# Layer 1's node table made inside layer 0's edge loop, in a four-layer graph network

### What is the reference?

```python
x = _layernorm(x + _L0_gnn_ref(x, node_vec1, edge_attr_16, edge_attr_4, src, dst, ...), axis=-1)
x = _layernorm(x + _L1_gnn_ref(x, edge_index, edge_attr_4, node_vec1, ...), axis=-1)
x = _layernorm(x + _L2_gnn_ref(x, node_vec1, edge_attr_4, edge_attr_8, ...), axis=-1)
x = _layernorm(x + _L3_gnn_ref(x, node_vec1, src, dst, edge_attr_4, edge_attr_10, ...), axis=-1)
# layer 1, per edge, all of it linear in the node's row:
xj = node_features[col]
m0 = s @ Wm_ss * dist * INV8 + jnp.einsum('eui,ei->eu', v, r_vec) @ Wm_vv * (INV_SQRT3 * INV_SQRT32)
m1 = (s @ Wm_sv)[:, :, None] * r_vec[:, None, :] * INV8 + jnp.einsum('eui,uw->ewi', v, Wm_vs) * dist[:, :, None] * INV_SQRT32
m0 = m0 + s @ Lm_s * INV8
m1 = m1 + jnp.einsum('eui,uw->ewi', v, Lm_v) * INV_SQRT32
```

### Which lines change?

One constant. Layer 0 joins layer 2 in `HEADS`.

```diff
 EARLY = NB - U
-HEADS = (2,)
+HEADS = (0, 2)
```

### Where does the old version spend its time?

One profiled execution on the slowest core, in us unless ns is written; L12 is line 12 of the kernel. 1 busy time (PEld: TensorE's weight loads), 2 busy tenths in 40 slices (PEclk: granted clock), 3 DMA queues, 4 the chain that ended last, 5 costly groups with the idle time before them and its releaser, 6 DMA issues.

```text
span 5372.8 us, 113845 instructions
## 1 busy us (share of the span) xinstructions
PE 4207.8 (78%) x22938; PEld 2549.7 (47%) x22939; DVE 2846.2 (53%) x8004; ACT 2025.4 (38%) x6652; POOL 3390.2 (63%) x3399
## 2 busy tenths in 40 slices
PE   3888888878666666658888877888888878888888
PEld 2444444444455555546666653334344344444554
DVE  5465666653333333336666664555555545555554
ACT  1333333333222222235555552344444433444443
POOL 0777777752777777732233334777777657777776
PEclk8889888988877777789999987898888889999999
DMA  2222222222222222233333312222222222232222
GB/s 75 71 71 71 71 72 71 71 64 98 79 80 79 79 79 79 79 103 94 97 96 96 94 49 56 69 71 71 71 71 71 66 55 71 72 73 72 72 73 69
DMA packets 317442, 406.13 MB, mean 76 GB/s; under 512 B 124984, under 2 KB 228136, under 8 KB 317240
## 3 DMA queue, kind: packets, MB, share of 16 engines
q0 software_dynamic: 156288, 267.35, 18.9%
q1 hardware_dynamic: 155542, 135.00, 9.2%
q10 hardware_dynamic: 5538, 3.00, 0.3%
HBM read 319.26 MB, written 85.77 MB: 75 GB/s over the span
## 4 chain that ended last, share of the span: by engine, by line
POOL 18%; issue 15%; PE 8%; DMA 7%; DVE 3%; DVEq 2%; SPq 1%; ACT 1%; POOLq 1%; ACTq 0%
POOL gathered L641 14%; DMA gathered<-msgs 4%; DMA idx_slot<-in_src_t 3%; POOL aggT L679 2%; POOL aggT L672 2%; PE ps L1253 1%; PE ps L1084 1%; PE ps L1066 1%; PE ps L1284 1%; PE ps L1241 1%; PE ps L1077 1%; PE ps L1028 1%; PE ps L1058 0%; DVEq L339 0%; DVEq L343 0%
## 5 line engine op out<-in xcount | busy, mean ns | idle before, releaser
L641 POOL DMA_INDIRECT gathered<-table,idx_slot x2448 | 2338.5, 955 | 1011.9 <-issue 990.2
L886 ACT ACTIVATE ebuf<-ps,mask_k 128x96 f32<-128x96 f32 (+1 forms) x3030 | 752.8, 340 | 988.7 <-PE ps L1077 969.4
L623 POOL DMA_INDIRECT msgs<-gathered,idx_slot x808 | 788.2, 976 | 362.8 <-issue 177.7
L1084 PE MATMUL ps<-ebuf 128*128 128x448 f32 (+1 forms) x1512 | 816.5, 624 | 212.4 <-DVE ebuf L1759 99.1
L1783 DVE TENSOR_TENSOR ebuf<-ps,gathered 128x256 f32<-128x256 f32 x606 | 257.1, 424 | 1027.9 <-POOLq L639 922.4
L1066 PE MATMUL ps<-w,hidT 64*128 64x192 f32 (+1 forms) x4872 | 724.4, 361 | 5.6 <-ACT hidT L758 5.0
L1066 PEld LDWEIGHTS ps<-w,hidT 64*128 64x128 f32 (+1 forms) x4872 | 539.7, 197 | 348.0 <-issue 262.8
L1788 DVE TENSOR_TENSOR ebuf<-ps,gathered 128x384 f32<-128x384 f32 x1212 | 613.7, 548 | 0.0
L1077 PE MATMUL ps<-ebuf 128*32 128x320 f32 x4848 | 460.2, 452 | 181.0 <-DVE ebuf L1793 180.5
L1058 PE MATMUL ps<-attr,w 128*128 128x256 f32 (+1 forms) x1224 | 520.8, 509 | 37.6 <-DMA attr<-in_a8T 15.6
L672 POOL TENSOR_TENSOR aggT<-x_all,conv_all 128x1024 f32 x75 | 142.1, 1923 | 588.5 <-DVEq L1570 579.5
(11 more groups left out here) (341 smaller groups left out, 5415.0 us busy)
## 6 DMA issues: line engine op xcount, KB each, us to landing
gathered<-msgs SPq DMA_DIRECT2D x244, 322.0 KB, 3.1
gathered<-table,idx_slot POOLq DMA_INDIRECT x2448
ebuf<-table SPq DMA_DIRECT2D x202, 75.0 KB
msgs<-gathered,idx_slot POOLq DMA_INDIRECT x808, 2.4
table<-ebuf SPq DMA_DIRECT2D x25, 400.0 KB, 2.3
attr<-in_a16T SPq DMA_DIRECT2D x408, 16.0 KB
attr<-in_a8T SPq DMA_DIRECT2D x408, 8.0 KB
table<-row_out SPq DMA_DIRECT2D x75, 80.0 KB, 1.6
```

What stands on the lines that cost most here:

```text
L623: pool.indirect_dma_start(msgs[:, :], bass.IndirectOffsetOnAxis(ap=idx_slot[:, s0:s0 + 1], axis=0), gathered[:, h, j, :], None).then_inc(q ...
L641: pool.indirect_dma_start(gathered[:, h, j, 0:D], None, table[l][:, :], bass.IndirectOffsetOnAxis(ap=idx_slot[:, h * BT + j:h * BT + j + 1 ...
L886: last = nc.scalar.activation(stage[:, a, c1:c1 + V * m].rearrange("p (m c) -> p m c", c=V), win_chunks[:, c0:c0 + step * (m - 1) + 1:step ...
L1084: mm(ps_node[:, 0:wagg], s2[:, a, :], stage[:, a, 0:wagg], start=False, stop=False)\
```

### How fast was the old version?

| what | value |
|---|---|
| median of 3 runs | 5363.39 us (5355.65 to 5367.04) |
| profiled execution, own time | 5376.01 us |
| its span | 5372.8 us |
| mean granted clock of TensorE | 0.884 |
| busy PE / DVE / ACT / POOL | 4207.8 / 2846.2 / 2025.4 / 3390.2 us |
| first and last start of layer 0's gathers | 136.4 to 1176.1 us |
| table 1 stores | 25, over 78.22 us from 1200.37 us |

### What was predicted before the run?

GpSimd's gathers were taken to pace the first layer's loop; 5363.4 us less 67.8 us for four table rounds plus 32 us of added block work gave 5327.6 us, predicted as 5328 us, range 5304 to 5355 us.

### Faster or slower?

New time over old: 0.9915, so faster.

The changed kernel takes 5321.18 us (median of 5 runs, 5312.98 to 5325.8) against 5367.04 us (median of 5, 5355.65 to 5371.09): a ratio of 0.9915, with a 95% interval of 0.9901 to 0.9929. It is 45.9 us faster; 5328 us with a range of 5304 to 5355 us had been forecast.

What follows compares the result with a forecast made beforehand.

Steps and rivals of the forecast that it cites:

- four rounds of 16.95 us: Table stage between the first two layers: only one of five rounds stays, so 67.8 us go from the path.
- 32 us added, 1.6 us a block: First layer's loop: normalisation, table loads, copies, transposes, matmuls and stores added in 20 of 25 blocks cost 32 us in all.
- There is next to no slack there.: Block ends of the first layer's loop: GpSimd waited 13 times, 4.0 us in all, so most of VectorE's extra 2 us reaches it.
- The way to the other side: Block boundaries: serial TensorE and ScalarE steps delay first products over 3.4 us; at 4.3 us a block, 86 us, time 5382 us.

### Why was the prediction right, and which of its steps missed?

The main cause of the gain is the one forecast: the stage that made layer 1's table ran 25 blocks in five rounds with all gathers stopped, and now runs one round. The forecast took 67.8 us for four rounds of 16.95 us. From VectorE's last product of layer 0 to layer 1's first matmul the traces show 113.0 us before and 44.8 after, 68.2 us less; with the rounds taken away alone, their rows left as zeros and nothing put into the loop, it was 69.8 us less. This term was right. (Cut at layer 0's last gather it looks like 73.0 us, but the loop's last eight gathers feed no product and came late after the change.)

**"32 us added, 1.6 us a block".** This term was mis-sized. From the first gather to the last product the loop got 20.1 us longer, 1.0 us a block. One held-up store near the end makes 4.5 to 5 of them, which leaves some 15 us for the 20 blocks, under 0.8 us a block, and not all of that is VectorE.

**"There is next to no slack there."** This step failed. It read 13 short waits of GpSimd for products, 4.0 us in all, as a sign that most further time on VectorE would reach GpSimd. The timelines show otherwise. From the last product ahead of a block's end to the first one behind it, before the change:

```profile
607.83 0.42 DVE L1783 TENSOR_TENSOR ebuf<-ps,gathered 128x256 f32<-128x256 f32 x1 [2.74 <-POOLq L639]
...
621.90 0.42 DVE L1783 TENSOR_TENSOR ebuf<-ps,gathered 128x256 f32<-128x256 f32 x1 [0.17 <-issue]
```

and after it:

```profile
822.71 0.42 DVE L1783 TENSOR_TENSOR ebuf<-ps,gathered 128x256 f32<-128x256 f32 x1 [2.52 <-POOLq L639]
...
839.57 0.42 DVE L1783 TENSOR_TENSOR ebuf<-ps,gathered 128x256 f32<-128x256 f32 x1 [0.18 <-issue]
```

That is 14.07 us and 16.86 us, 2.8 us more (the forecast had over 2 us), and in the middle of the loop every block's end shows nearly the same: 14.1 to 14.3 us before, 16.8 to 17.1 after. GpSimd then waited 0.4 us longer than its 0.30 (the gap ahead of the gather at 842.37 us was 0.73 us). With four gather buffers most of the addition was still covered: fifteen such waits cost 5.9 us in all. That VectorE's time at this point is what makes them is shown by the run in which the ranking, 4.8 us a block, stood behind the loop: none of the fifteen was left.

**What the forecast didn't have: SyncE.** The store of a block's new rows was priced by its bytes alone. No cost of the bytes shows: with 80 KB a store instead of 400 KB the gathers took 1067.4 us against 1064.6. But its place in SyncE's order costs. The last block is short; SyncE, through with its loads, stood at the store of block 19's rows until ScalarE had them at 1185.77 us, and issued the loop's last indices at 1191.68 us. GpSimd stood for 10.41 us. With the store moved behind those loads the gathers took 1054.5 us, 10.1 us less. Layer 1's start came only 4.5 us earlier: the gathers that had stood were the eight surplus ones, and the last products had been held up by 4.5 us.

**The way to the other side** was TensorE and ScalarE handing PSUM to each other at each boundary, at over 3.4 us a block. TensorE did wait for ScalarE's row copies, 21.6 us over 20 blocks ahead of L1130. But at most boundaries it was back in time: behind those steps it still waited for VectorE's one-hot matrix (L1759), 1.50 us at 837.98 us of the trace after. And VectorE's own idle time ahead of that matrix grew from 3.00 to 3.14 us only, so the 2.8 us were its added work and not the hand-over. At three boundaries TensorE's granted clock was 0.50, and there TensorE's chain did end last: SyncE's index loads came late behind attribute loads that wait for TensorE, and GpSimd lost 1.1 us in all. With the ranking behind the loop it lost 2.3 us so.

```profile
837.98 1.87 PE L1084 MATMUL ps<-ebuf 128*128 128x449 f32 x2 [1.50 <-DVE ebuf L1759]
```

So the sum, -67.8 + 32 = -35.8 us, missed the -44.0 us of the traces and the -45.9 us of the medians mainly by the added term: they are -68.2, +20.1, and +4.1 at the start. That the added term erred by 12 us and not by more is in part luck. Of VectorE's added time 6 to 9 us reached GpSimd (5.9 us of waits, and at most the 3.2 us by which the long gathers grew) where 32 were put down to it. The held-up store, 4.9 us of pauses that stay open and TensorE's 1.1 us, which the forecast didn't have, make up most of the rest.

The +4.1 us ahead of the first gather isn't explained. The start ranged from 128.6 to 141.6 us over the experiments, in which that part of the program is nearly the same.

### What carries over to other kernels?

Moving a serial stage into a loop that another engine paces pays for the most part, as long as the added work fits what the buffers cover: here 68.2 us went and 20.1 came back. Before pricing the added work, measure the slack from product to product at the block's end and compare it with what the buffers hold; short waits of the pacing engine don't say that the slack is zero. And for each in-order queue that gets a new instruction with a wait, look at what stands behind it in the shortest block: a store priced by its bytes may cost by its place. Cut the stages at an event on the path: the last gather here feeds no product, and a cut at it makes both terms 5 us too large. And where the profile names an engine for a wait, look whether what it made had long been done.

### What did the runs show of the hardware?

A gather that began while VectorE ran the ranking's scan (L1741, two inputs from SBUF) didn't finish before it. In the trace before the scan ran from 612.66 to 614.55 us, in the trace after from 830.21 to 832.10 us:

```profile
613.75 1.56 POOL L641 DMA_INDIRECT gathered<-table,idx_slot  x1 [0.31 <-issue]
```
```profile
830.21 1.89 DVE L1741 TENSOR_TENSOR_SCAN agg_in<-agg_in 128x832 f32<-128x832 f32 x1
830.60 2.26 POOL L641 DMA_INDIRECT gathered<-table,idx_slot  x1 [0.30 <-issue]
```

Both gathers ended 0.76 us behind the scan's end, though one had started 1.09 us into it and the other 0.39 us. All 24 gathers that began under the scan before the change, and all 25 after it, ended 0.75 to 0.77 us behind its end. They cost 17.9 of the 19.9 us of long gathers before and 18.2 of the 23.1 after; with the ranking behind the loop 2.4 us of long gathers were left. The section "SBUF: two separate sides" of the Trainium skill's page "SBUF — State Buffer" tells of a port pair that VectorE and GpSimd share under an exclusive lock, and that GpSimd can't write the descriptors of its own transfers while a VectorE instruction in a two-port mode holds it. That the scan is such a holder no run shows by itself. The fixed distance from the scan's end agrees with a lock rather than with shared bandwidth. No run takes the scan away alone, but the traces tell it from the ranking's tensor-tensor operations of 1.02 us (L1744, L1746): the 25 gathers that began under those after the change took 0.94 to 0.97 us.

Twice in the loop GpSimd stood for 2.09 us ahead of the second gather of a batch, where no wait stands in the program (553.25 and 958.56 us after; also with the ranking moved, at 663.38 and 926.84 us; not before), and twice for 0.92 and 1.01 us. In every trace that has such pauses in layer 0's loop they stand ahead of the gathers numbered 218, 322, 426, 530 or 634, which are 104 apart; no trace has all five. In the changed kernel they cost 4.9 us. What they are stays open:

```profile
550.22 0.94 POOL L641 DMA_INDIRECT gathered<-table,idx_slot  x1 [0.73 <-issue]
553.25 0.94 POOL L641 DMA_INDIRECT gathered<-table,idx_slot  x1 [2.09 <-issue]
```
